# Shared expert of a mixture-of-experts block: chunks of tokens outside, the four quarters of its hidden rows inside

### What does this kernel compute?

```python
def _L0_ffn_ref(x, router_w, router_bias, gate_w, up_w, down_w, sgate_w, sup_w, sdown_w):
    ...
    sel = jnp.take_along_axis(expert_out, topk_idx[:, :, None], axis=1)
    out = (sel * topk_scores.astype(flat.dtype)[:, :, None]).sum(axis=1)
    out = out + jax.nn.silu(flat @ sgate_w.T) * (flat @ sup_w.T) @ sdown_w.T
    return out.reshape(B, T, D)
...
h = _layernorm(x, axis=-1) * (1 + cb) + sb
x = x + gb * _L0_ffn_ref(h, ...)
return x
```

### What does the change do?

The two loops of the shared expert change places: step `at` is now quarter `at % 4` of chunk `at // 4`. The four quarters of the down product add up in one PSUM bank (`start` at the first matmul of a chunk, `stop` at the last quarter), and VectorE adds a chunk to `y` once, after its fourth quarter. The first four chunks are closed and stored right there; chunks 4 to 6 are closed after their last combine (steps 21, 25 and 29), chunk 7 at the end. The split weights of all four quarters stay in SBUF. For room, the turned down weights lie in `x_t` and the raw weights of the odd quarters in `hid_t`, both of which the expert loop uses; so only quarter 0 is loaded ahead, and quarters 1 to 3 after the last store of the expert loop. TensorE turns quarters 0 and 1 before the first gate product, and quarters 2 and 3 in steps 0 and 1.

```diff
@@ -1555,18 +1555,19 @@
             return ctx.enter_context(nc.psum_tensor(name, shape, F32))
 
         GATE, UP, DOWN = range(3)
-        raw = sb("raw_s", [P, 2, 3, P])
-        w_hi, w_lo = sb("ew_hi", [P, 2, 2, P], F32R), sb("ew_lo", [P, 2, 2, P], F32R)
-        downt = sb("downt", [P, 2, P])
+        raw_first = sb("raw_s", [P, 3, P])
+        w_hi, w_lo = sb("ew_hi", [P, TOPK, 2, P], F32R), sb("ew_lo", [P, TOPK, 2, P], F32R)
         y = sb("y", [P, ALL, D])
         rows, y_rows = sb("rows", [P, BUFS, QUAD, D]), sb("y_rows", [P, BUFS, QUAD, D])
         x_t, hid_b, hid_t = sb("x_t", [P, 2, 2, P]), sb("hid_b", [P, 2, 2, H]), sb("hid_t", [P, 2, 2, P])
         silu_b = sb("silu_b", [P, 2, 2, H])
         fetched = sb("fetched", [P, PT, TOPK, D])
 
+        downt = x_t[:].rearrange("p a b c -> p (a b) c")
+        raw = [raw_first[:], hid_t[:].rearrange("p a b c -> p (a b) c")[:, 0:3, :]]
         silu, hid = [rows[:, 2 * k:2 * k + 2].rearrange("p t j d -> p t (j d)") for k in range(2)]
         ps_a, ps_b, ps_c, ps_d = [ps(f"ps_{x}", [P, 2, BANK]) for x in "abcd"]
-        ps_g, ps_u, ps_y, ps_w = ps_a, ps_b, ps_c, ps_d[:, 0, 0:3 * P].rearrange("p (w c) -> p w c", w=3)
+        ps_g, ps_u, ps_y, ps_w = ps_a, ps_b, ps_c, ps_d[:, :, 0:3 * P].rearrange("p a (w c) -> p a w c", w=3)
         raw_in = [sem("raw_s_in0"), sem("raw_s_in1")]
         wt_full, hi_done, wt_ready = sem("swt_full"), sem("ew_hi_done"), sem("wt_ready")
         g_full, u_full, silu_done, hid_done, y_full, y_added = (
@@ -1589,7 +1590,7 @@
                     sp.wait_ge(wt_full, n + 1)
                     cols = slice(n * H, (n + 1) * H)
                     for j, w in enumerate((sgate_w[cols, :], sup_w[cols, :], sdown_w[:, cols])):
-                        sp.dma_start(raw[:, n % 2, j, :], w).then_inc(raw_in[n % 2], 16)
+                        sp.dma_start(raw[n % 2][:, j, :], w).then_inc(raw_in[n % 2], 16)
 
                 def load(g, quad, buf):
                     sp.dma_start(rows[:, buf], h_blocks[g][:, bass.ds(quad * QUAD - g * PART_BLOCKS, QUAD), :]).then_inc(rows_in[buf], 16)
@@ -1609,7 +1610,6 @@
                             store(g - 1, first + k - BUFS, k)
                     if g == 0:
                         fetch_shared(0)
-                        fetch_shared(1)
                     with sp.Fori(1, PART_QUADS // BUFS) as i:
                         for k in range(BUFS):
                             quad = i * BUFS + (first + k)
@@ -1618,7 +1618,7 @@
                             store(g, quad - BUFS, k)
                 for k in range(BUFS):
                     store(PARTS - 1, PARTS * PART_QUADS - BUFS + k, k)
-                for n in range(2, TOPK):
+                for n in range(1, TOPK):
                     fetch_shared(n)
                 for ch in range(CHUNKS):
                     sp.wait_ge(out_ready, ch + 1)
@@ -1649,48 +1649,52 @@
                 mm, tr = nc.tensor.matmul, nc.tensor.transpose
                 pe.sem_inc(wt_full, 2)
 
-                def prepare(n, par):
-
-                    pe.wait_ge(raw_in[par], n // 2 * 48 + 48)
+                def prepare(n):
+
+                    pe.wait_ge(raw_in[n % 2], n // 2 * 48 + 48)
+                    if n > 1:
+                        pe.wait_ge(wt_ready, n - 1)
                     for w in range(3):
-                        last = tr(ps_w[:, w, :], raw[:, par, w, :], ident[:])
+                        last = tr(ps_w[:, n % 2, w, :], raw[n % 2][:, w, :], ident[:])
                     last.then_inc(wt_full, 1)
 
-                def hidden(n, par, ch):
-                    k = ch % 2
+                def hidden(at):
+
+                    n, k, ch = at % TOPK, at % 2, at // TOPK
                     cs = slice(ch * BANK, (ch + 1) * BANK)
+                    pe.wait_ge(wt_ready, n + 1)
                     for w, dst, free, full in ((GATE, ps_g, silu_done, g_full), (UP, ps_u, hid_done, u_full)):
-                        pe.wait_ge(free, n * CHUNKS + ch + 1)
-                        mm(dst[:, k, :], w_hi[:, par, w, :], ht_hi[:, cs], start=True, stop=False)
-                        mm(dst[:, k, :], w_hi[:, par, w, :], ht_lo[:, cs], start=False, stop=False)
-                        mm(dst[:, k, :], w_lo[:, par, w, :], ht_hi[:, cs], start=False, stop=True).then_inc(full, 1)
-
-                def shared_down(n, par, ch):
-                    k = ch % 2
-                    pe.wait_ge(hid_done, n * CHUNKS + ch + 3)
-                    pe.wait_ge(y_added, n * CHUNKS + ch + 1)
+                        pe.wait_ge(free, at + 1)
+                        mm(dst[:, k, :], w_hi[:, n, w, :], ht_hi[:, cs], start=True, stop=False)
+                        mm(dst[:, k, :], w_hi[:, n, w, :], ht_lo[:, cs], start=False, stop=False)
+                        mm(dst[:, k, :], w_lo[:, n, w, :], ht_hi[:, cs], start=False, stop=True).then_inc(full, 1)
+
+                def shared_down(at):
+
+                    n, k, ch = at % TOPK, at % 2, at // TOPK
+                    pe.wait_ge(hid_done, at + 3)
+                    if n == 0 and ch > 1:
+                        pe.wait_ge(y_added, ch - 1)
                     for t in range(CT):
-                        last = mm(ps_y[:, k, t * P:(t + 1) * P], hid[:, k, t * P:(t + 1) * P], downt[:, par, :],
-                                  start=True, stop=True)
-                    last.then_inc(y_full, 1)
+                        last = mm(ps_y[:, ch % 2, t * P:(t + 1) * P], hid[:, k, t * P:(t + 1) * P], downt[:, n, :],
+                                  start=n == 0 and t == 0, stop=n == TOPK - 1,
+                                  skip_group_check=True)
+                    if n == TOPK - 1:
+                        last.then_inc(y_full, 1)
 
                 def shared():
 
                     for full in (xt_done, gated, hidt_done, yb_done):
                         pe.wait_ge(full, PAIRS_OF_BLOCKS + 2)
-                    prepare(0, 0)
-                    pe.wait_ge(wt_ready, 1)
-                    hidden(0, 0, 0)
-                    for n in range(TOPK):
-                        for ch in range(CHUNKS):
-                            if ch + 1 < CHUNKS:
-                                hidden(n, n % 2, ch + 1)
-                            elif n + 1 < TOPK:
-                                pe.wait_ge(wt_ready, n + 2)
-                                hidden(n + 1, (n + 1) % 2, 0)
-                            if ch == CHUNKS // 2 and n + 1 < TOPK:
-                                prepare(n + 1, (n + 1) % 2)
-                            shared_down(n, n % 2, ch)
+                    for n in range(2):
+                        prepare(n)
+                    hidden(0)
+                    for at in range(TOPK * CHUNKS):
+                        if at + 1 < TOPK * CHUNKS:
+                            hidden(at + 1)
+                        if at < 2:
+                            prepare(at + 2)
+                        shared_down(at)
 
                 def turn_rows(q, k):
                     quad, half = k // 2 % BUFS, k % 2
@@ -1793,30 +1797,31 @@
                 silu_rows(PAIRS_OF_BLOCKS - 1, 1)
 
                 act.sem_inc(silu_done, 2)
-                with act.Fori(0, TOPK) as n:
-                    for ch in range(CHUNKS):
-                        k = ch % 2
-                        act.wait_ge(g_full, n * CHUNKS + ch + 1)
-                        act.wait_ge(hid_done, n * CHUNKS + ch + 1)
+                with act.Fori(0, CHUNKS) as ch:
+                    for n in range(TOPK):
+                        k = n % 2
+                        act.wait_ge(g_full, ch * TOPK + n + 1)
+                        act.wait_ge(hid_done, ch * TOPK + n + 1)
                         nc.scalar.activation(silu[:, k, :], ps_g[:, k, :], ACT.Silu).then_inc(silu_done, 1)
 
             @block.vector
             def _(dve):
                 dve.sem_inc(hid_done, 2)
-                dve.sem_inc(y_added, 2)
-
-                def prepare(n, par):
+
+                def prepare(n):
+                    if n == 0:
+                        dve.wait_ge(gu_full, PAIRS_OF_BLOCKS + 2)
                     dve.wait_ge(wt_full, n + 3)
-                    nc.vector.tensor_copy(w_hi[:, par, :, :], ps_w[:, 0:2, :]).then_inc(hi_done, 1)
-                    nc.vector.tensor_copy(downt[:, par, :], ps_w[:, DOWN, :])
+                    nc.vector.tensor_copy(w_hi[:, n, :, :], ps_w[:, n % 2, 0:2, :]).then_inc(hi_done, 1)
+                    nc.vector.tensor_copy(downt[:, n, :], ps_w[:, n % 2, DOWN, :])
                     dve.wait_ge(hi_done, n + 1)
-                    nc.vector.tensor_tensor(w_lo[:, par, :, :], ps_w[:, 0:2, :], f32(w_hi[:, par, :, :]), ALU.subtract
+                    nc.vector.tensor_tensor(w_lo[:, n, :, :], ps_w[:, n % 2, 0:2, :], f32(w_hi[:, n, :, :]), ALU.subtract
                                             ).then_inc(wt_ready, 1)
 
-                def gate(n, ch):
-                    k = ch % 2
```

(53 more changed lines are left out.)

### What does the profiler show before the change?

One profiled execution on the slowest core, in us unless ns is written; L12 is line 12 of the kernel. 1 busy time (PEld: TensorE's weight loads), 2 busy tenths in 40 slices (PEclk: granted clock), 3 DMA queues, 4 the chain that ended last, 5 costly groups with the idle time before them and its releaser, 6 DMA issues. The chain is left out here.

```text
span 1600.7 us, 27390 instructions
## 1 busy us (share of the span) xinstructions
PE 1475.2 (92%) x9278; PEld 856.4 (54%) x9281; DVE 1180.4 (74%) x2223; ACT 694.2 (43%) x1207; POOL 376.6 (24%) x543
## 2 busy tenths in 40 slices
PE   5999999999999999999999999999997649999995
PEld 3454555454555545455555454545543428778783
DVE  7867677878677787877777879796774655555788
ACT  4654444444444444464444444444442524334221
POOL 1101000001001010000000101017840027557573
PEclk9999999999999999999999999999998659999998
DMA  9100000000000000000000000001100526557312
GB/s 355 77 2 2 2 2 2 2 2 2 2 1 2 1 2 2 2 2 2 2 2 2 1 2 2 2 5 41 43 24 1 148 67 198 172 168 192 104 53 81
DMA packets 111834, 70.79 MB, mean 44 GB/s; under 512 B 32672, under 2 KB 103904, under 8 KB 111712
## 3 DMA queue, kind: packets, MB, share of 16 engines
q1 hardware_dynamic: 103376, 51.98, 11.2%
q0 software_dynamic: 8192, 16.79, 3.7%
q10 hardware_dynamic: 144, 0.39, 0.1%
HBM read 32.70 MB, written 35.65 MB: 43 GB/s over the span
## 5 line engine op out<-in xcount | busy, mean ns | idle before, releaser
L1109 DVE TENSOR_REDUCE part_max<-ps_mx 128x2 f32<-128x256 f32 (+1 forms) x379 | 363.3, 959 | 179.1 <-PE ps_mx L542 111.9
L870 ACT ACTIVATE probs_t<-ps_st 128x1024 f32<-128x1024 f32 (+3 forms) x384 | 311.5, 811 | 409.4 <-PE ps_st L522 365.6
L441 POOL TENSOR_SCALAR_AFFINE_SELECT probs_t<-probs_t 128x256 f32<-128x256 f32 x256 | 113.1, 442 | 1012.0 <-ACT probs_t L870 1011.7
L567 PE MATMUL ps_o<-probs_t,v_two 128*64 128x512 f32 (+3 forms) x1536 | 331.2, 510 | 0.1
L1179 DVE TENSOR_TENSOR sums<-sums,probs_t 128x1024 f32<-128x1024 f32 (+3 forms) x256 | 218.7, 854 | 31.7 <-POOL probs_t L441 26.1
L522 PE MATMUL ps_st<-q_hi,k_hi 64*128 64x512 f32 (+2 forms) x768 | 174.3, 450 | 1.4 <-DVE part_max L1109 1.4
L522 PEld LDWEIGHTS ps_st<-q_hi,k_hi 64*128 64x128 f32 x768 | 71.7, 183 | 190.3 <-issue 154.7
L567 PEld LDWEIGHTS ps_o<-probs_t,v_two 128*64 128x64 f32 x1536 | 78.9, 135 | 142.4 <-issue 105.8
L538 PE MATMUL ps_mx<-k_hi,q_hi 64*128 64x256 f32 (+1 forms) x758 | 136.8, 357 | 12.9 <-DVE part_max L1109 9.3
L1644 POOL DMA_INDIRECT fetched<-sorted_y,slot x128 | 122.2, 955 | 69.5 <-issue 38.4
L522 PE MATMUL ps_st<-shift,ones_r 64*128 64x512 f32 (+2 forms) x768 | 134.1, 345 | 0.0
(11 more groups left out here) (313 smaller groups left out, 2405.3 us busy)
## 6 DMA issues: line engine op xcount, KB each, us to landing
sorted_h<-h_first SPq DMA_DIRECT2D x24, 512.0 KB, 6.1
rows<-sorted_h SPq DMA_DIRECT2D x48, 256.0 KB
sorted_y<-y_rows SPq DMA_DIRECT2D x48, 256.0 KB, 2.4
xs<-in_L_attn_x_BSE SPq DMA_DIRECT2D x4, 512.0 KB, 9.7
inv_row<-inv_parts SPq DMA_DIRECT2D x128, 4.0 KB
raw<-in_L_ffn_gate_w SPq DMA_DIRECT2D x8, 256.0 KB, 3.1
raw<-in_L_ffn_up_w SPq DMA_DIRECT2D x8, 256.0 KB, 3.4
raw<-in_L_ffn_down_w SPq DMA_DIRECT2D x8, 256.0 KB, 4.0
```

Of the source, the lines that this page charges most:

```text
L441: nc.gpsimd.affine_select(out=d, in_=d, compare_op=ALU.is_ge, fill=0.0, base=0, pattern=[[0, 2], [1, P]], channel_multiplier=-1).then_inc( ...
L567: last = mm(ps_o[cols, off:BANK], v_two[:, p // 2 % 2, kb, p % 2, cols], probs_t[:, u % RING, hd, off:BANK], start=(kb == 0), stop=(kb == ...
L870: nc.scalar.activation(probs_t[:, u % RING, :, off:BANK], ps_st[:, u % 2, :, off:BANK], ACT.Exp).then_inc(exp_done, 1)
L1109: nc.vector.tensor_reduce(part_max[:, :, m], banks[:, :, 0:n], AX.X, ALU.max, negate=True).then_inc(max_done, 1)
```

### How long did it take before?

| what | value |
| --- | --- |
| median of three runs (lowest, highest) | 1599.62 us (1597.04, 1602.89) |
| profiled execution, its own time | 1602.42 us |
| its span in the trace | 1600.7 us |
| granted TensorE clock, mean of the span | 0.968 |
| busy: PE, DVE, ACT, POOL | 92%, 74%, 43%, 24% |
| stretch 1540 to 1560 us, busy: PE, DVE, POOL | 19.78, 15.69, 15.12 of 20 us |
| stretch 1560 to 1580 us, busy: PE, DVE, POOL | 15.11, 18.85, 15.43 of 20 us |
| median time to landing: a quarter's gate, up and down weights | 2.1, 2.3, 2.7 us |
| median time to landing: a store of 256 KB (`sorted_y`, `out`) | 2.3 us |
| first and last indirect fetch of the second part start at | 1500.69, 1580.61 us |

### What was predicted before the run?

TensorE's steps end near 1583; GpSimd's fetching bounds the end: last instruction 1581.55 plus about 2.3 us landing gives 1584, then 6.4 and 2.7 us bring the span's end near 1593. Predicted 1592.5 us, range 1588.5 to 1599.0.

### Faster or slower?

About level: a run takes 0.37% less time than it did.

The kernel took 1593.38 us (median of 9 runs, 1592.38 to 1596.24), and the kernel before 1599.17 us beside it (9 runs, 1597.04 to 1602.89): a ratio of 0.9963, 95% interval 0.9953 to 0.9974, which is 4.2 to 7.5 us faster.

A forecast was written before the change was run, and what follows sets the result against it.

The forecast's parts named there:

- The steps: Shared expert: TensorE's 2.27 us pace with small stalls, last step ending near 1583 against the last addition at 1590.84 before.
- small stalls: Shared expert's steps at TensorE's pace: 4 us of stalls in all.
- The first gate product: Start of the shared expert: waits up to 2.7 us for quarter 1's landing and comes near 1501.5.
- turning (transposing) quarters 2 and 3: TensorE in the shared expert: adds some 4 us to the steps.
- the 32 steps with all stalls: Shared expert: 32 steps of 2.27 us (73 us), some 4 us of turning and 4 us of stalls.
- The new limit: End of the stage: GpSimd's fetching sets the end, with chunk 7 there at 1584.
- Nothing here shortens: GpSimd's chain of fetches: not shortened by the change, its last instruction ending at 1581.55.
- the landing: After GpSimd's last fetch instruction: about 2.3 us until the data are there, estimated from the stores.
- The tail: After the last addition: 6.4 us to the end of the close, then 2.7 us to the span's end; both stay.
- The gain: Whole span: ends near 1593, 7.5 us earlier, of the 8 to 9 us the steps alone would give.
- the late weights: Start of the shared expert: quarter 1, loaded only after the expert loop, delays the first gate product by up to 2.7 us.
- The closes: VectorE in the shared expert: spread over the stage, one per chunk within about 9 us of work, against TensorE's 9.1 us.

### Why the prediction held in its sum, and which of its terms did not

The main cause: 24 of the 32 additions of the shared expert to SBUF left VectorE, because PSUM adds the quarters up. VectorE no longer sets the pace of most steps, the last addition ends 8.9 us earlier (85.6 us after the end of the expert loop, 94.5 before), and then GpSimd's fetches set the end. Shown by putting the additions back in the new loop order: 1602.95 us beside 1600.62 for the kernel before, a ratio of 1.0015 (1.0000 to 1.0029), the last addition at 95.8 us. Nothing of the gain is left.

- **The steps.** The forecast took TensorE's 2.27 us as the pace of a step, with small stalls, and had the last step end near 1583 us, 8 to 9 us earlier. Measured, with the 1.82 us by which the earlier stages happened to be shorter added: the last addition starts at 1582.0. The mechanism held: 25 of the 31 distances between the gate products of two steps are 2.26 to 2.32 us. The parts came out differently from how they were summed. The first gate product was put at 1501.5 and came at 1501.62; turning (transposing) quarters 2 and 3 was put at 4 us and cost 2.2 (two steps of 3.30 and 3.40 us instead of 2.27 each); the 32 steps with all stalls were put at 81 us and took 80.4, so the other stalls took more than the 4 us granted to them, about 5.5. Three steps of 3.15 us, each right behind one of the first three closes, make 2.6 of these; the way from the last gate product to the last addition, 4.7 us where a step has 2.27, makes 2.4; and the first step, at half clock (a granted clock of 0.50), 0.4. Turning and stalls were off against each other, so it is partly luck that the sum fits so closely.
- **The new limit.** The forecast had the fetches set the end, with chunk 7 there at 1584 us; it was there at 1584.28 on the same clock. Two terms were off, against each other. "Nothing here shortens" the fetching was true, but it grew: 80.98 us from the first to the last start, 79.92 before, as more of the fetches were longer than 0.94 us (12 of 64 at 1.00 us or more, 8 before). And the landing was put at 2.3 us behind the end of the last fetch instruction and took 1.54 (1580.92 to 1582.46). The Trainium skill, Perfetto Trace Analysis, section "DMA Instruction — SWDGE (GPSIMD)", says that the profiler ends such an instruction when the last descriptor is written, not when the data have moved; the trace agrees, by these 1.54 us. That the fetches do set the end was shown twice: four more of them cost the new kernel 4.8 us and the old one nothing, and loading quarter 1 ahead brought the last addition 3.2 us forward without a gain in time that can be told (a ratio of 0.9960 beside 0.9963).
- **The tail.** Combines and close of chunk 7 were put at 6.4 us and the store at 2.7; they took 6.31 (1582.48 to 1588.79) and 2.71.
- **The gain.** 7.5 us were forecast; the stage shows 7.4 in the two traces (103.62 to 96.24 us from the end of the expert loop) and the medians 5.8 (4.2 to 7.5). The difference of 1.6 us is not found in the stage; the stages ahead of it end at instants up to 5.8 us apart in the seven traces, though ahead of it only the loads of quarter 1 were moved, and whether they account for it stays open.
- **Where the rest of the saving went.** VectorE lost about 17 us of additions, the last addition moved by 8.9, and the end by 7.4. Of the first difference 2.3 us are the late weights (the first gate product comes 4.54 us after the end of the expert loop, 2.25 before); the rest, not taken apart further, lies in steps that TensorE now paces, so that time freed on VectorE no longer shortens them. The second, 1.5 us, is the wait for the last fetch. The half clock is hardly a part of it, as the kernel before has it at the same place (a granted clock of 0.57 over four us in both).
- **The closes.** The forecast counted their spreading with the gain. With the closes (times `mod`, plus the residual) put back into the last seven steps, the time stayed at 1593.7 us, a ratio of 0.9948 (0.9931 to 0.9964). Its one trace has the last addition 2.3 us later and the span ending 2.1 us later, less than the 3 to 5 us in time that the spreading would be worth if it had made the gain: spread closes save late, but cost three earlier steps 2.6 us. A gain from spreading is therefore not shown.

### What carries over to other kernels?

Take partial sums into PSUM where the engine that adds them sets the pace: here 24 additions of 0.69 us brought the last one forward by 8.9 us. Before changing it, find the chain beside it that will end next, by its last start and landing, since that caps the gain. Here the last fetch had landed 8.6 us before VectorE took it up (1591.66 us; landed near 1583.1, an estimate from its start at 1580.61 and the 2.48 us to landing of after), and in the new kernel VectorE waits 1.6 us for it. Once the other chain sets the end, a true shortening of the first, like loading the weights ahead (3.2 us on the last addition), gives nothing that the times can tell.

### What did the runs show of the hardware?

TensorE's granted clock fell at the start of this stage, with and without the late weights. These are rows of busy time by stretch (PE, PEld, DVE, ACT, POOL, granted clock, DMA share, GB/s), first before, then after, then with quarter 1 loaded ahead:

```profile
1496.00:1500.00 4.00, 2.11 (x12) 1.43 (x12) 2.00 (x6) 0.00 (x0) 0.00 (x0) 1.00 0.49 152
1500.00:1504.00 4.00, 4.00 (x14) 3.13 (x13) 0.69 (x1) 1.19 (x2) 2.70 (x3) 0.57 0.21 61
```

```profile
1495.00:1499.00 4.00, 0.74 (x5) 0.34 (x4) 1.38 (x4) 0.00 (x0) 0.00 (x0) 1.00 0.60 168
1499.00:1503.00 4.00, 3.76 (x11) 3.08 (x12) 1.15 (x4) 0.60 (x1) 3.08 (x4) 0.57 0.46 123
```

```profile
1490.00:1494.00 4.00, 2.37 (x17) 1.78 (x16) 2.47 (x8) 0.00 (x0) 0.00 (x0) 1.00 0.45 136
1494.00:1498.00 4.00, 4.00 (x23) 3.33 (x23) 2.35 (x7) 1.20 (x2) 2.26 (x3) 1.00 0.40 109
```

In before TensorE was busy 2.11 us of four, in after 0.74, and the next four show 0.57 in both, mostly the level of 1.2 GHz; with the load ahead it was busy 2.37 us and the clock stayed at 1.00. So the late weights are not needed for the fall, and one trace does not show that loading them ahead prevents it. The low level also lasted longer in three other traces of the new loop order: the third gate product came 4.36 to 4.47 us behind the second with the closes late, the additions back or four more fetches, and 3.30 in after. Why is open. At the low level matmuls of 512 columns start 0.42 to 0.43 us apart (1500.37 to 1500.79) instead of 0.23. The Trainium skill, TensorE: Matmul & The Clock Gate, section "Wait — 56ns, not 53.3ns?", gives 426.7 ns at 1.2 GHz and 215.7 ns at 2.4 GHz; the trace agrees with the first, and is a little above the second.

The indirect fetches are not of one length: most take 0.94 to 0.97 us, but some 1.00 to 1.41, 8 of the second part's 64 in the kernel before, 12 in after, 18 with quarter 1 loaded ahead. Against 0.94 us each, these add 1.2, 2.3 and 4.1 us to the chain of fetches, which ends last in the second and third of these kernels. Over the seven traces, 44 of the 77 fetches that overlap a close on VectorE take 1.00 us or more, and 34 of the 379 others. The two go together; no run changed this alone, so what stretches them stays open.
